# A limit on the weight loads in flight in a fused transformer block on eight cores

### What does this kernel compute?

```python
m = silu(mod) @ w_ada + b_ada                    # nine 256-wide shifts, scales, gates
h = ln(x) * (1 + sc_msa) + sh_msa
x = x + self_attn(h) * g_msa                     # 16 heads of 16, 128 tokens       ("S")
h = ln(x) * (1 + sc_mca) + sh_mca
x = x + topk_cross_attn(h, context) * g_mca      # keeps 16 scores of 128           ("X")
h = ln(x) * (1 + sc_mlp) + sh_mlp
x = x + swiglu(h) * g_mlp                        # 256 -> 2 x 1024 -> 256           ("M")
xq, xkv = ada_ln(x, c, Wss_q), ada_ln(ctx, c, Wss_kv)                             # ("L", "C")
q, k, v = xq @ Wq + bq, *split(xkv @ Wkv + bkv)
return x + softmax(q @ k.T / 4) @ v @ Wp + bp
```

### What does the change do?

SP still issues the same 27 loads in the same order. The first six are issued as before. From the seventh on, SP first waits until the load three places ahead in the list has landed. "mods S 0" on ScalarE's queue, the data, the tiles and all other engines are as before.

```diff
+AHEAD = 3
 SP_LOADS = ("cond", "x", "cols", "mods S 1", "qk S", "v S", "ctx", "rows S", "gate biases", "gate S", "out S", "kv X",
             "mods X", "q X", "rows", "gate X", "out X", "mods C", "kv L", "mods M", "m1a", "m1b", "gate M", "m2",
             "mods L", "q L", "out L")
@@ block.sync
-            for name in SP_LOADS:
+            for i, name in enumerate(SP_LOADS):
                 dst, src, loaded = loads[name]
+                if i >= 2 * AHEAD:
+                    sp.wait_ge(loads[SP_LOADS[i - AHEAD]][2], 16)
                 sp.dma_start(dst, src).then_inc(loaded, 16)
```

### What does the profiler show before the change?

One profiled execution on the slowest core, in us unless ns is written; L12 is line 12 of the kernel. 1 busy time (PEld: TensorE's weight loads), 2 busy tenths in 40 slices (PEclk: granted clock), 3 DMA queues, 4 the chain that ended last, 5 costly groups with the idle time before them and its releaser, 6 DMA issues.

```text
span 113.7 us, 2849 instructions; the slowest of 8 cores (112.6 to 113.7 us)
## 1 busy us (share of the span) xinstructions
PE 101.4 (89%) x920; PEld 82.0 (72%) x920; DVE 82.6 (73%) x345; ACT 71.8 (63%) x237; POOL 38.2 (34%) x72
## 2 busy tenths in 40 slices
PE   6999999989999788699698899899699999798990
PEld 6998889669885564468378799668599777565650
DVE  0370689887839999999899999763606429999921
ACT  4003739999930699698559999720256622989950
POOL 5040210992304002597995916404120001211110
PEclk9999999999999999999999999999999999999998
DMA  1799999999999750060000000000000000000011
GB/s 26 202 203 287 359 383 268 324 333 324 304 361 346 276 107 12 1 95 9 0 0 0 6 6 0 0 0 0 6 0 0 0 0 0 0 6 0 0 46 46
DMA packets 5085, 12.32 MB, mean 108 GB/s; under 512 B 776, under 2 KB 1360, under 8 KB 4944
## 3 DMA queue, kind: packets, MB, share of 16 engines
q1 hardware_dynamic: 4928, 11.89, 34.8%
q10 hardware_dynamic: 144, 0.26, 0.7%
HBM read 11.89 MB, written 0.27 MB: 107 GB/s over the span
## 4 chain that ended last, share of the span: by engine, by line
PE 50%; ACT 28%; DMA 6%; DVE 5%; issue 4%; POOL 4%; SPq 1%; DVEq 0%; ACTq 0%; POOLq 0%
ACT probs L824 11%; PE bank L1247 8%; PE bank L1368 8%; DMA w_mods_S<-in_w_mods_S 6%; PE bank L1323 6%; ACT probs_t L846 5%; PE bank L1377 5%; PE bank L1262 4%; PE bank L1359 4%; PE bank L1239 4%; PE bank L1343 3%; POOL probs L712 3%; PE bank L1152 3%; ACT h_t_S L765 2%; ACT scores L859 2%
## 5 line engine op out<-in xcount | busy, mean ns | idle before, releaser
L824 ACT ACTIVATE probs<-bank,minus_max 128x128 f32<-128x128 f32 x64 | 20.9, 409 | 4.0 <-DVE minus_max L1011 4.0
L671 POOL TENSOR_TENSOR ln_rstd<-ln_mv,minus_half 128x1 f32<-128x1 f32 x10 | 5.6, 557 | 34.9 <-DVE ln_mv L966 34.9
L1323 PE MATMUL bank<-ident,probs 128*128 128x128 f32 x96 | 14.5, 278 | 2.0 <-POOL probs L712 1.1
L1368 PE MATMUL bank<-h_t_S,w_m 128*128 128x128 f32 x128 | 14.9, 276 | 1.1 <-ACT h_t_S L765 1.1
L846 ACT COPY probs_t<-bank 128x512 f32<-128x512 f32 x24 | 14.0, 626 | 2.8 <-PE bank L1323 2.7
L1368 PEld LDWEIGHTS bank<-h_t_S,w_m 128*128 128x128 f32 x128 | 14.5, 192 | 1.3 <-issue 1.3
L1323 PEld LDWEIGHTS bank<-ident,probs 128*128 128x128 f32 x96 | 10.6, 141 | 5.7 <-issue 4.1
L765 ACT ACTIVATE h_t_S<-bank,mod_all 128x128 f32<-128x128 f32 x16 | 6.4, 462 | 12.0 <-DVE mod_all L926 6.5
L1152 PE MATMUL bank<-ident 128*128 128x128 f32 x68 | 9.4, 282 | 2.1 <-ACT probs L824 0.9
L712 POOL TENSOR_TENSOR probs<-probs,left 128x512 f32<-128x512 f32 x7 | 9.9, 1420 | 3.1 <-ACT left L747 2.9
L1011 DVE TENSOR_REDUCE minus_max<-bank 128x4 f32<-128x512 f32 x16 | 10.3, 678 | 0.7 <-PE bank L1262 0.6
(11 more groups left out here) (131 smaller groups left out, 216.8 us busy)
## 6 DMA issues: line engine op xcount, KB each, us to landing
w_m<-in_w_m1a SPq DMA_DIRECT2D x1, 1024.0 KB, 18.5
w_m<-in_w_m1b SPq DMA_DIRECT2D x1, 1024.0 KB, 21.2
w_m<-in_w_m SPq DMA_DIRECT2D x1, 1024.0 KB, 18.8
bias_rows<-in_bias_rows SPq DMA_DIRECT2D x1, 640.0 KB, 12.2
w_qkv<-in_w_qk_S SPq DMA_DIRECT2D x1, 512.0 KB, 7.6
w_kv_X<-in_w_kv_X SPq DMA_DIRECT2D x1, 512.0 KB, 8.8
w_mods_X<-in_w_mods_X SPq DMA_DIRECT2D x1, 512.0 KB, 11.4
w_mods_C<-in_w_mods_C SPq DMA_DIRECT2D x1, 512.0 KB, 13.7
```

The lines of the kernel that those rows point to most:

```text
L824: e = nc.scalar.activation(probs[:, n, i], src[i], ACT.Exp, bias=minus_max[:, n, i:i + 1], accum_out=None if k == "X" else sums[:, n, at:a ...
L1323: e = nc.tensor.transpose(d[:, P * j:P * j + P], probs[:, n, SLOTS * g + j], ident[:])
L1368: e = nc.tensor.matmul(d[:, P * j:P * j + P], w_m1[:, c, at:at + P], h_t["M"][:, n, c], start=(c == 0), stop=(c == CK - 1))
```

### What were the times without the change?

| | |
|---|---|
| median of 4 runs | 117.6 us (115.91, 126.26, 115.51, 119.29) |
| profiled execution | 115.52 us, span of its slowest core 113.7 us |
| spans of the eight cores | 112.6 to 113.7 us |
| busy: PE / PEld / DVE / ACT / POOL | 101.4 / 82.0 / 82.6 / 71.8 / 38.2 us |
| share of the chain: PE / ACT / DMA / DVE | 50% / 28% / 6% / 5% |
| read from HBM by one core | 11.89 MB |

### What happened to the run time?

The edit cost 4.2% of the run time.

| | before | after |
|---|---|---|
| median | 116.06 us (10 runs, 115.08 to 126.26) | 120.39 us (7 runs, 119.98 to 121.72) |
| ratio | 1 | 1.042, 95% interval 1.036 to 1.049 |
| profiled execution | 115.52 us | 121.72 us |
| spans of the eight cores | 112.6 to 113.7 us | 113.4 to 119.9 us |
| mean granted clock of TensorE | 0.996 to 1.000 | 0.957 to 1.000 |

A forecast was written before the change was run, and what follows sets the result against it. It took loads to bound only the first 9 us, then the chain through TensorE, ScalarE and VectorE. Small load gaps and early stalls summed to 0 to +0.3 us: likeliest 116.7 us, range 115.2 to 118.4.

The forecast's parts named there:

- the rate of the stream: SP's loads: three of 256 KB per 2.9 us trip give about 270 GB/s, larger ones cover it; end 41 to 43 us.
- all later loads have several microseconds: SP's loads behind "gate S": each has several microseconds to spare.
- The two places that the prediction called tight: Early loads: ctx lands at 12.3 to 13 us, stalling VectorE at most 0.4; "gate S" at 15.5 to 16, read about 17.
- A little may come back if less traffic lets 'mods S 1' land sooner: Start of the kernel: less traffic may bring the load for the first modulation product, at 8.90 us, sooner; a little gain.
- The way to the other side: Small early loads: gaps add up, "gate S" lands near 19 us, holds TensorE 2 us or more; 119.5 us, slower chance 0.13.
- some 2 us later, ahead of their use: Gate rows for X, sent behind SP's last load: go out some 2 us later, still before they are needed.

### Why was the prediction wrong?

**The main cause.** With three loads in flight the stream of weights ran at 212 GB/s in place of 290 between 9 and 35 us on core 3. The 256 KB weight "gate M" landed at 44.3 us in place of 37.5; TensorE, which works through its parts in order and needed it at about 41 us, stood idle for 3.5 us, and its matmuls ran at a lower clock behind it, for another 1.0 us. The span of that core grew by 5.1 us, and those of the four other cores that waited over 2 us by 3.4 to 6.6 us. With six loads in flight and the same kind of waits on SP, the stream ran at 294 GB/s and the time was that of the kernel before (116.23 us against 116.06, ratio 1.001, interval 0.997 to 1.006). That is the run that shows the cause. With three in flight the kernel took 120.39 us, ratio 1.042. With no limit at all and only "gate M" put last in the list, every core waited 1.0 to 3.0 us for it and the ratio was 1.031; with the limit kept and "gate M" moved forward, TensorE waited up to 5.1 us for the next weight, "mods L", and the kernel took 123.49 us (ratio 1.070).

**The step that failed: the rate of the stream.** The prediction took 2.9 us, the time of a 2 KB load from issue to landing, as the fixed cost of a trip, put three 256 KB loads into each such trip, got 270 GB/s, let the larger loads behind cover the trip wholly, and concluded that the stream would end at 41 to 43 us and that the kernel would lose 0 to 0.3 us; it lost 4.3. A trip was much longer than 2.9 us. The chain that ended last on core 3 of the changed kernel shows it (start us, us, what): each load in it is the one whose landing let SP issue the next.

```profile
9.24 4.72 DMA bias_rows<-in_bias_rows_S
13.97 4.77 DMA w_out_S<-in_w_out_S
18.76 4.65 DMA w_q_X<-in_w_q_X
23.43 6.00 DMA w_out_X<-in_w_out_X
29.44 6.68 DMA w_mods_M<-in_w_mods_M
36.13 8.16 DMA w_gate_M<-in_w_gate_M
44.43 1.07 PE bank L1211 x8
```

The first four trips, 9.24 to 29.44 us, carry 12 loads of 4416 KB together, which is 224 GB/s. The three loads of a trip share the DMA engines. With little beside it a 256 KB load can be as quick as the 2 KB one, which took 2.7 us on this core: ctx took 2.7 us and "out L", with only the tail of two loads ahead of it, 3.3 us. But "gate S", also 256 KB, took 4.2 us behind 384 KB of bias rows, and "gate M" 8.2 us behind the two 1 MB loads m1a and m1b. The prediction gave three loads together the time of one small load. The larger loads did not cover the trip either: from 25 to 30 us, with loads of 512 KB among the three, the stream ran at 178 GB/s in place of 319.

And "three in flight" is not 768 KB in flight: SP issues in order and waits for one given load, so while the 384 KB of bias rows were under way, the other two places held 64 and 256 KB. In the timeline of SP on core 3 of the changed kernel:

```profile
9.24 0.33 SPq L636 DMA_DIRECT2D bias_rows<-in_bias_rows_S  x1
9.92 0.51 SPq L636 DMA_DIRECT2D gate_biases<-in_gate_biases  x1
10.61 0.43 SPq L636 DMA_DIRECT2D w_gate_S<-in_w_gate_S  x1
13.97 0.33 SPq L636 DMA_DIRECT2D w_out_S<-in_w_out_S  x1
```

From 11.0 to 13.97 us SP issued nothing, with at most 704 KB under way. The last load landed at 46.8 to 51.1 us over the eight cores, not at 41 to 43; in the kernel before it landed at 41.5 to 43.7. The Trainium skill, page "DMA: Bandwidth & Descriptors", section "Anatomy of one DMA", counts a fixed cost of about 2.0 us and the bytes on top for a transfer issued by GpSimd. These loads are issued by SP; 2.0 + 0.6 = 2.6 us for 256 KB is an estimate by that page, from its figures for the other issuer, and 2.7 and 3.3 us were measured here. The form, with the bytes on top of the fixed part, is the one that the prediction lacked when it put 768 KB into 2.9 us. The section "Rules for kernel authors" of that page of the Trainium skill advises, for overlap with compute, to issue a DMA early and to wait on its semaphore late. The traces agree: issued at 15.7 us on core 3, "gate M" had landed 2.9 us ahead of its product; issued at 36.1 us, it held TensorE for 3.5 us.

**The step that followed from it: "all later loads have several microseconds".** This was roughly true of "gate M" in the kernel before (landed at 35.8 to 38.2 us, for a product at 40.1 to 41.4 us), and was weighed against a stream that ends nearly where it did. The delay of "gate M" was 2.3 to 7.9 us. No deadline behind 20 us had been worked out load by load, and the ones of 41 and 45 us were the ones that broke. The two places that the prediction called tight held: ctx, the context, landed at 10.3 to 11.7 us against 10.5 to 12.1 before (the prediction had 12.3 to 13), as it left at 6.3 to 8.0 us, not at 8.9; VectorE waited for it on one core, 0.2 us. "gate S" landed at 13.8 to 15.8 us, ahead of its product at about 17.

**"A little may come back if less traffic lets 'mods S 1' land sooner": nearly right.** "mods S 1", which the first modulation product waits for, landed at 6.3 to 8.0 us against 7.1 to 8.9 before. Before, TensorE had waited at most 0.4 us for it, so this gives back next to nothing. The 8.90 us of the core shown before was the latest of the eight.

**The way to the other side was the right mechanism at the wrong load.** The prediction named a late "gate S" that holds TensorE for 2 us or more, at 119.5 us, and gave slower 13%. A late load did hold TensorE for 2.4 to 3.5 us, 24 us further on, at "gate M"; the delay had built up until then, and so the deadlines late in the stream have to be checked as well as the first ones.

**The lower clock was left out.** Around the wait of TensorE its granted clock fell from the upper of the two levels, 2.4 GHz, to the lower, 1.2 GHz: on core 3 it was 1.00 on average from 41 to 44 us, while the engine stood idle, and 0.72 from 44 to 50. With "gate M" moved forward a wait of 5.1 us was followed by a stretch of 5 us granted 0.50 throughout. With twelve products of the identity (2.84 us) put ahead of the wait for "gate M", the clock of core 3 stayed at 1.00 and its delay did not grow: 3.2 us at the product of "gate M" and 3.1 us at the end, where the changed kernel had 4.1 and 5.1. So the clock is worth about 1 us of the 5.1 on that core. The median of that run was 120.20 us, so a gain for the whole kernel is not shown. The Trainium skill, page "TensorE: Matmul & The Clock Gate", section "HAM oscillation — how this bites in real kernels", describes waits on DMA that let the clock drop and make the work behind them cost more; the traces agree, with 1.07 us for 0.63 on the eight matmuls of "gate M".

**The gate rows of X, "some 2 us later, ahead of their use": wrong in both, and not the main cause.** These are rows that SP stores to DRAM and loads back for GpSimd. Their load was issued at 46.3 to 50.5 us against 39.7 to 43.5, 2.8 to 9.6 us later, as SP stores them behind its last held load, and GpSimd waited up to 2.8 us on four cores. With them alone issued earlier GpSimd waited on no core and the kernel took 121.26 us (119.30 to 122.25): nothing was won while "gate M" was late. On the slowest core of the profile, which had both waits (2.4 and 2.8 us), the clock dropped a second time (0.50 from 60 to 65 us) and the span was 2 us above the next; core 1 had both too (3.2 and 1.7 us) and ended with the others at 117.4 us. How much of the 2 us comes from the gate rows was not separated.

### What carries over to other kernels?

A limit on the transfers in flight is a limit on bytes in flight: work out the rate from the time that loads of the real size take beside each other (4.7 to 6.0 us here), and from the smallest loads that can fill the places, not from the trip of an almost empty one (2.9 us). Then carry the slower rate through to the end of the stream and compare every landing with the place at which an in-order engine reads it; the first one missed stops the engine, and moving that load forward handed the wait to the next one here (4.2% slower became 7.0%). Look at all cores: three of eight nearly escaped, and the slowest set the time.

### What did the runs show of the hardware?

Held loads cost SP less time to issue: 0.33 to 0.55 us each on core 3, against 0.4 to 0.8 us in the kernel before and up to 2.85 us in its backlog (3.3 us on other cores, where single held loads took up to 2.6 us too). It bought nothing, as the loads of the kernel before landed earlier all the same. A wait of TensorE can cost more than its length: beside 3.5 us of wait the span of core 3 grew by 5.1 us, about 1 us of it by the lower clock, and beside 5.1 us of wait that of core 5 grew by 7.3 us (112.9 to 120.2) with "gate M" moved forward. The cores differ: with the same program and the same limit "gate M" landed at 40.2 us on core 5 and at 44.3 on core 3.
